# Normalising stages of a two-layer network, unrolled over sixteen batches with deeper buffers and a new split of the copies

**Trace summary.** One profiled execution on the slowest core, in us unless ns is written; L12 is line 12 of the kernel. 1 busy time (PEld: TensorE's weight loads), 2 busy tenths in 40 slices (PEclk: granted clock), 3 DMA queues, 4 the chain that ended last, 5 costly groups with the idle time before them and its releaser, 6 DMA issues. The chain is left out here.

```text
span 1920.2 us, 28801 instructions
## 1 busy us (share of the span) xinstructions
PE 1432.1 (75%) x8462; PEld 1174.9 (61%) x8462; DVE 1163.3 (61%) x2466; ACT 746.6 (39%) x1181; POOL 532.3 (28%) x854
## 2 busy tenths in 40 slices
PE   4577999997462499999999533487999994177776
PEld 3466788886241388888888423385888883145554
DVE  4622588887366555444444267522688886588886
ACT  2412455553241133333333122222555552077765
POOL 1100155566111311111110256200255665011111
PEclk7678999998696599999999755587999997588988
DMA  6432022222472133344441587343122221112221
GB/s 194 139 89 76 17 67 73 61 70 66 140 229 84 46 113 115 120 121 122 127 127 42 157 241 243 118 132 121 35 73 60 71 74 49 34 57 74 83 89 58
DMA packets 152117, 192.42 MB, mean 100 GB/s; under 512 B 11737, under 2 KB 103417, under 8 KB 152061
## 3 DMA queue, kind: packets, MB, share of 16 engines
q1 hardware_dynamic: 118061, 129.16, 22.7%
q10 hardware_dynamic: 24784, 34.24, 6.0%
q0 software_dynamic: 9216, 28.32, 4.9%
HBM read 125.63 MB, written 66.06 MB: 100 GB/s over the span
## 5 line engine op out<-in xcount | busy, mean ns | idle before, releaser
L724 PE MATMUL g_y<-L_z,L_pt 128*128 128x192 f32 x1024 | 195.8, 335 | 1.5 <-ACT L_pt L937 0.5
L724 PEld LDWEIGHTS g_y<-L_z,L_pt 128*128 128x128 f32 x1024 | 165.6, 192 | 6.8 <-ACT L_pt L937 6.8
L882 POOL TENSOR_TENSOR L_xr<-L_xr,L_lnb 128x192 f32<-128x192 f32 x128 | 105.6, 853 | 204.5 <-DMA L_xr<-x 108.5
L1221 POOL DMA_INDIRECT x_xin<-xn_rows,x_index x64 | 64.2, 1003 | 298.2 <-PE ex_t L1235 150.5
L929 ACT ACTIVATE L_e<-g_s,L_nm 128x512 f32<-128x512 f32 x128 | 88.0, 687 | 78.7 <-DVE L_nm L770 77.5
L692 PE MATMUL g_z<-L_kw,L_xnT 96*128 96x192 f32 x512 | 96.8, 344 | 26.1 <-DVE L_v L800 26.1
L692 PEld LDWEIGHTS g_z<-L_kw,L_xnT 96*128 96x128 f32 x512 | 87.1, 198 | 38.2 <-DVE L_v L800 38.2
L1315 DVE TENSOR_TENSOR x_mid<-ex_g,x_sig 128x480 f32<-128x480 f32 (+1 forms) x48 | 31.4, 654 | 122.5 <-ACT x_sig L1390 122.5
L770 DVE TENSOR_REDUCE L_nm<-g_s 128x1 f32<-128x512 f32 x128 | 87.5, 684 | 25.4 <-PE g_s L701 24.6
L779 DVE SCALAR_TENSOR_TENSOR L_p<-L_e,L_rl,L_adj 128x512 f32<-128x512 f32 x128 | 99.1, 774 | 4.7 <-DVE L_rl L777 0.3
L1368 ACT ACTIVATE x_xh<-ex_t 128x480 fp32r<-128x480 f32 x64 | 36.6, 572 | 160.1 <-PE ex_t L1235 151.8
(11 more groups left out here) (273 smaller groups left out, 3791.9 us busy)
## 6 DMA issues: line engine op xcount, KB each, us to landing
xn_rows<-L_xnT SPq DMA_DIRECT2D x48, 384.0 KB, 3.7
L_xnT<-xn_rows SPq DMA_DIRECT2D x48, 384.0 KB, 3.4
y_slots<-x_yo ACTq DMA_DIRECT2D x64, 240.0 KB, 2.4
x<-L_y SPq DMA_DIRECT2D x32, 384.0 KB, 2.7
L_xa<-in_x SPq DMA_DIRECT2D x16, 384.0 KB, 4.0
L_raw<-xn_rows SPq DMA_DIRECT2D x16, 384.0 KB, 3.4
L_xr<-in_x SPq DMA_DIRECT2D x16, 384.0 KB, 3.8
L_xa<-x SPq DMA_DIRECT2D x16, 384.0 KB, 4.1
```

Of the source, the lines that this page charges most:

```text
L724: last = nc.tensor.matmul(out, pt[k % 2][:, P * c:P * c + P], z[q][:, c, :], start=False, stop=(c == NK - 1))
L882: last = nc.gpsimd.tensor_tensor(v_, v_, gain(s.lnb), ALU.add)
```

**Timings so far.**

| | before |
|---|---|
| median time | 1924.47 us |
| the profiled execution's own time | 1922.03 us |
| its span | 1920.2 us |
| PE (TensorE matmul) busy | 1432.1 us, 75% |
| DVE (VectorE) busy | 1163.3 us, 61% |
| ACT (ScalarE) busy | 746.6 us, 39% |
| POOL (GpSimd) busy | 532.3 us, 28% |
| granted TensorE clock, mean | 0.854 of full speed |
| DMA, whole span | 192.42 MB, 100 GB/s |

**Task.**

```python
def _ln_c(v, eps=1e-06):            # over the 512 nodes
    m = jnp.mean(v, axis=1, keepdims=True); s = jnp.var(v, axis=1, keepdims=True)
    return (v - m) / jnp.sqrt(s + eps)
x = x + _L0_conv_ref(_ln_c(x), ...)          # stage n0 normalises for this
t = _to_tokens(x)                            # 3072 tokens of 512
t = t + _L0_ffn_ref(_ln_t(t), Wr, Wg, Wu, Wd)   # stage n1 normalises for this, and forms xf @ Wr.T
x = _from_tokens(t, x)
x = x + _L1_conv_ref(_ln_c(x), ...)
t = _to_tokens(x)
t = t + _L1_ffn_ref(_ln_t(t), w_up, w_down)
```

**Change tried.** Both stages are written out batch by batch, with constants in the waits. Four slabs are loaded ahead into four buffers, and the load of slab b+4 is issued after the stores of batch b. Normalised rows go to four buffers, raw rows to three; a store is issued in two halves, and the raw stores move from ScalarE's queue to SyncE's. Stage n0 has three PSUM tiles for turned slabs, n1 has two. The seven-instruction statistics (two bn_stats and five small ones) become two bn_stats, two bn_aggr and one addition. In n0 ScalarE copies the turned-back nodes out of PSUM in place of VectorE. In n1 VectorE copies them, two batches behind the statistics, into two buffers, and the logits three batches behind.

```diff
+def since(eng, sem, n):
+
+    if n > 0:
+        eng.wait_ge(sem, n)
+
+
+def stats_of(nc, s, step, rows, q, eps):
+
+
+    nc.vector.bn_stats(s.bst[0:HALF, 0, :], rows[0])
+    step(nc.vector.bn_stats(s.bst[0:HALF, 1, :], rows[1]))
+    nc.vector.bn_aggr(s.mv[0:HALF, q, 0, :], s.bst[0:HALF, 0, :])
+    step(nc.vector.bn_aggr(s.mv[0:HALF, q, 1, :], s.bst[0:HALF, 1, :]))
+    return nc.vector.tensor_scalar(s.vt[0:HALF, q, :], s.mv[0:HALF, q, :, 1], eps, None, ALU.add)
+
+
+def root(nc, s, q):
+
+    return nc.gpsimd.tensor_tensor(s.rs[0:HALF, q, :], s.vt[0:HALF, q, :], s.mhalf[0:HALF, :], ALU.pow)
+
+
+def shift(nc, s, q):
+
+    return nc.vector.scalar_tensor_tensor(out=s.nm[0:HALF, q, :], in0=s.mv[0:HALF, q, :, 0], scalar=-1.0,
+                                          in1=s.rs[0:HALF, q, :], op0=ALU.mult, op1=ALU.mult)
+
+
...
     route = keep is not None
+    D = 2 if route else 3
     with ExitStack() as ctx:
         (xa_in, sent, kept, slab_turned, stats_done, var_done, rstd_done, shift_done, xn_done, xn_turned,
          nodes_sb, logits_done, logits_sb, raw_done) = s.sems(
             tag,
...
+            "xa_in*4 sent*4 kept*3 slab_turned stats_done var_done rstd_done shift_done xn_done "
             "xn_turned nodes_sb logits_done logits_sb raw_done")
-        xa, xnT, raw = [s.xa0, s.xa1], [s.xnT0, s.xnT1], [s.raw0, s.raw1]
...
+        xa = [s.xa0, s.xa1, s.xr0, s.xr1]
+        xn = pairs(halves_of(s.xnT0, s.xnT1) + [t[0:HALF, :] for t in (s.e0, s.e1, s.p0, s.p1)])
+        raw = pairs(halves_of(s.raw0, s.raw1) + [t[0:HALF, :] for t in (s.pt0, s.pt1)])
+        na = [s.na, s.sqr]
+        psx = [ctx.enter_context(nc.psum_tensor(f"{tag}_psx{q}", [P, 2, 512], F32)) for q in range(D)]
         psa = ctx.enter_context(nc.psum_tensor(f"{tag}_psa", [P, 2, 512], F32))
...
+        psl = ctx.enter_context(nc.psum_tensor(f"{tag}_psl", [P, 512], F32)) if route else None
         with nc.Block() as block:
             @block.sync
             def _(sp):
...
-                        sp.wait_ge(slab_turned, free(b + 2, 2))
...
-                turns(sp, turn)
...
+                def load(b):
+                    since(sp, slab_turned, b - 3)
+                    sp.dma_start(xa[b % 4][:, :, :], src[b]).then_inc(xa_in[b % 4], 16)
+                for b in range(4):
+                    load(b)
+                for b in range(B):
+                    if route:
+                        sp.wait_ge(raw_done, b + 1)
+                        for h in range(2):
+                            sp.dma_start(keep[b][:, h, :], raw[b % 3][h]).then_inc(kept[b % 3], 16)
+                    sp.wait_ge(xn_done, b + 1)
+                    for h in range(2):
+                        sp.dma_start(xn_rows[b][:, h, :], xn[b % 4][h]).then_inc(sent[b % 4], 16)
+                    if b + 4 < B:
+                        load(b + 4)
+                for z in range(4):
+                    sp.wait_ge(sent[z], B // 4 * 32)
+                for z in range(3) if route else ():
+                    sp.wait_ge(kept[z], len(range(z, B, 3)) * 32)
             @block.tensor
             def _(pe):
...
+                def turn_slab(b):
+                    pe.wait_ge(xa_in[b % 4], (b // 4 + 1) * 16)
+                    since(pe, xn_done, b - D + 1)
+                    if route:
+                        since(pe, raw_done, b - D + 1)
+                    for h in range(2):
+                        for k in range(NK):
+                            last = nc.tensor.transpose(psx[b % D][0:HALF, h, P * k:P * k + P],
+                                                       xa[b % 4][:, k, HALF * h:HALF * h + HALF], s.ident[:, :])
+                    last.then_inc(slab_turned, 1)
+                def logits(b):
+                    pe.wait_ge(nodes_sb, b + 1)
+                    since(pe, logits_sb, b)
+                    for k in range(NK):
+                        last = nc.tensor.matmul(psl[0:E, 0:CT], s.wr[:, k, :], na[b % 2][:, k, :],
+                                                start=(k == 0), stop=(k == NK - 1))
+                    last.then_inc(logits_done, 1)
+                def turn_back(b):
+                    pe.wait_ge(xn_done, b + 1)
+                    since(pe, nodes_sb, b)
+                    for k in range(NK):
                         for h in range(2):
...
-                turns(pe, turn)
+                            c0 = CT * (k % 2) + HALF * h
+                            last = nc.tensor.transpose(psa[:, k // 2, c0:c0 + HALF], xn[b % 4][h][:, P * k:P * k + P],
+                                                       s.ident[0:HALF, 0:HALF])
+                    last.then_inc(xn_turned, 1)
+                for b in range(D):
+                    turn_slab(b)
+                for b in range(B):
+                    if route and b > 0:
+                        logits(b - 1)
+                    turn_back(b)
+                    if b + D < B:
+                        turn_slab(b + D)
+                if route:
+                    logits(B - 1)
             @block.vector
             def _(dve):
...
                 step = Chain(dve, stats_done)
...
-                        node_stats(nc, s, step, 1 - q, eps).then_inc(var_done, 1)
...
-                        minus_mean(nc, s, dve, rstd_done, shift_done, b + 1, 1 - q)
...
-                        nc.vector.tensor_copy(dst, psa[:, :, 0:2 * CT]).then_inc(nodes_sb, 1)
...
-                        minus_mean(nc, s, dve, rstd_done, shift_done, b + 1, 1 - q)
...
-                turns(dve, turn)
+                def copy_nodes(b):
+                    dve.wait_ge(xn_turned, b + 1)
+                    since(dve, logits_done, b - 1)
+                    nc.vector.tensor_copy(na[b % 2][:, :, :].rearrange("p (a k) x -> p a (k x)", a=2),
+                                          psa[:, :, 0:2 * CT]).then_inc(nodes_sb, 1)
+                def copy_logits(b):
+                    dve.wait_ge(logits_done, b + 1)
+                    nc.vector.tensor_copy(s.logits[:, b * CT:b * CT + CT], psl[0:E, 0:CT]).then_inc(logits_sb, 1)
+                def take_shift(b):
+                    dve.wait_ge(rstd_done, b + 1)
+                    shift(nc, s, b % 2).then_inc(shift_done, 1)
+                def statistics(b):
+                    dve.wait_ge(slab_turned, b + 1)
+                    stats_of(nc, s, step, [psx[b % D][0:HALF, h, :] for h in range(2)], b % 2,
+                             eps).then_inc(var_done, 1)
+                for b in range(B + 3):
+                    if route and 0 <= b - 2 < B:
+                        copy_nodes(b - 2)
+                    if 0 <= b - 1 < B:
+                        take_shift(b - 1)
+                    if b < B:
+                        statistics(b)
+                    if route and 0 <= b - 3 < B:
+                        copy_logits(b - 3)
             @block.gpsimd
             def _(pool):
...
-                with pool.Fori(0, B // 2) as i:
...
+                for b in range(B):
+                    pool.wait_ge(var_done, b + 1)
+                    since(pool, xn_done, b - 1)
+                    root(nc, s, b % 2).then_inc(rstd_done, 1)
             @block.scalar
             def _(act):
...
                 if prefetch:
                     prefetch(act)
-                with act.Fori(0, B // 2) as i:
...
-                            nc.scalar.activation(raw[q][0:HALF, :, :], psx[q][0:HALF, :, :],
-                                                 ACT.Copy).then_inc(raw_done, 1)
...
-                        act.wait_ge(sent[q], dma_free(i))
...
-                            act.dma_start(keep[b], raw[q][0:HALF, :, :]).then_inc(kept[q], 16)
...
+                def keep_raw(b):
+                    act.wait_ge(var_done, b + 1)
+                    since(act, kept[b % 3], b // 3 * 32)
+                    for h in range(2):
+                        last = nc.scalar.activation(raw[b % 3][h], psx[b % D][0:HALF, h, :], ACT.Copy)
+                    last.then_inc(raw_done, 1)
+                def apply_norm(b):
+                    act.wait_ge(shift_done, b + 1)
+                    since(act, xn_turned, b - 3)
+                    since(act, sent[b % 4], b // 4 * 32)
+                    for h in range(2):
+                        last = nc.scalar.activation(xn[b % 4][h], psx[b % D][0:HALF, h, :], ACT.Identity,
+                                                    bias=s.nm[0:HALF, b % 2, h:h + 1], scale=s.rs[0:HALF, b % 2, h:h + 1])
+                    last.then_inc(xn_done, 1)
+                def copy_nodes(b):
+                    act.wait_ge(xn_turned, b + 1)
+                    nc.scalar.activation(
+                        s.shared[:, b * (NK * CT):(b + 1) * (NK * CT)].rearrange("p (a x) -> p a x", a=2),
+                        psa[:, :, 0:2 * CT], ACT.Copy).then_inc(nodes_sb, 1)
+                for b in range(B + 1):
+                    if route and b < B:
+                        keep_raw(b)
+                    if b < B:
```

(59 more changed lines are left out.)

**Estimate beforehand.** The batch-to-batch chain through double buffers was taken to bind both stages. Savings of 22 us (n0) and 10 us (n1), 1 us for semaphores and 2 us for collisions were written as 1924 - 33 + 2, about 1892 us; range 1878 to 1906.

**After the run.** The kernel needs nearly the same time, 0.47% less.

The changed kernel took 1913.06 us, the kernel before 1922.35 us in the same measurement: a ratio of 0.9953, 95% interval 0.9942 to 0.9964. It is faster by half a per cent, and 1892 us with a range of 1878 to 1906 us had been forecast. One of the six executions of the kernel before took 3712 us and does not enter the ratio.

A forecast was written before the change was run, and what follows sets the result against it.

The forecast's parts named there:

- VectorE's chain with GpSimd: In n0, two bn_stats, combined statistics, then variance to shift would bind: about 3.0 us a batch instead of 4.75, saving 22.
- The step from the variance to the shift: In n0, the part of VectorE's chain during which GpSimd takes the root, put at 1.05 us a batch.
- the forecast end at 71 us: n0, with about 3.0 us a batch and slower first slabs, should end near 71 instead of 93 us.
- the slow first slabs: At the start of n0, first slabs are slower because they compete with the weights; no separate size given.
- the circle shift, ScalarE, turning back, node copy: In n1, the new cycle from shift to next shift, with two ScalarE passes, was put at about 4.0 us a batch.
- full clock for the turning back: In n1's cycle, turning back takes 1.54 us, counted as about 0.9 us at full clock.
- The transfers: In n1, DMA needs 0.70 x 93 = 65 us, 4.07 a batch, pressing as hard; 4.5 us a batch expected, saving 10.
- The way to the slower side: Loads behind waiting stores on SyncE's queue: n1 at 6 us a batch, no n0 gain, 1940 us; slower had chance 0.04.
- 1 us back for semaphores: Over the whole kernel, more semaphores to clear would cost 1 us of the 32 us saved.
- transfers that collide: Over the whole kernel, colliding transfers would add 2 us to the forecast time.

The follow-up runs named there:

- function of before: The changed kernel with n1 alone running the normalising function of the kernel before, n0 as changed; measured 1895.25 us, ratio 0.9859 to the kernel before.

**Why the prediction was wrong.**

The main cause: the stage that makes the router's logits (n1) became slower, 110.0 us against 93.9, and gave back more than half of the 28 us that the other stage (n0) gained. The logits have a single PSUM tile, as they had before, but VectorE now empties it only after the statistics of a later batch. So TensorE has to wait for the tile in every batch, and with that wait its clock fell. With a second tile, and nothing else changed, that stage took 67.3 us and the kernel 1868.86 us instead of 1913.06. Emptying the single tile earlier was not tried, so what the order alone is worth stays open.

- **n0: right in kind, too cautious in size.** The prediction said that VectorE's chain with GpSimd would set the pace at 3.0 us a batch and save 22 us; 28.0 us were saved. The trace shows the chain setting the pace in twelve of the fifteen steps from shift to shift, at 2.63 to 2.68 us. The step from the variance to the shift was priced at 1.05 us and took 0.97; the statistics, from their first instruction to the variance, took 1.59 us (16.09 to 17.68 us), as priced. In the other three steps VectorE waited for a slab to be turned, and one of them, behind a late load, took 5.77 us. The mean of all fifteen is 2.97 us, so that the forecast 3.0 came out on the average is in part luck: a shorter chain and waits that were not counted made up for each other. The term that was too large is what the forecast end at 71 us leaves beside the sixteen batches, for the slow first slabs: some 15 us, where the trace has some 10 (57.7 less 16 times 2.97 us). ScalarE also loaded its table once in n0 instead of eight times at 1.28 us, which the prediction did not mention.

- **n1: the step that failed.** The prediction took the circle shift, ScalarE, turning back, node copy, about 4.0 us, for the longest in n1. A second circle is longer. TensorE's order is product of batch b-1, turning back of b; the product must wait until the logits of batch b-2 are copied out of their only tile; and VectorE, now written to run the logits copy three batches behind, does that at the end of its turn, after the node copy, the shift and the statistics of a later batch. Product, turning back, node copy, shift, statistics and logits copy therefore all stand in one row, 5.40 us at full clock, longer than the 5.15 us or so of before. The wait stood in the diff, `since(pe, logits_sb, b)`. With the second tile the pace fell to 3.46 us, and the circle that the prediction had priced at 4.0 became the one that binds.

- **The clock made it a loss.** In the circle TensorE waited up to 2.3 us for the logits copy, in fifteen of sixteen batches. The granted clock was 1.00 from 488 to 500 us, with that wait already there, and about 0.75 from 500 to 572 us. That is a mix, within each batch, of the two levels of 1.2 and 2.4 GHz: the product, the first work after the wait, took 2.72 us instead of 1.46, while the turning of a slab, the last work before the next wait, took 1.04 us as at full clock. A batch took up to 7.1 us. With twelve useless transposes in each gap the clock was 1.00 from 500 to 550 us, the batch took 5.41 us and the stage 94.5 us. So 15.5 us of the 42.7 us that separate 110.0 from 67.3 are clock, and the other 27.2 us the circle itself. The prediction had counted with full clock for the turning back and never asked what a longer wait would do to it. The Trainium skill (TensorE: Matmul & The Clock Gate, Part 1: The HAM clock gate) says that the throttled state is the default and that activity releases it; the run with the added transposes agrees, 1.00 against 0.75.

- **The transfers: too dear.** The prediction took the DMA share of n1, 0.70, times its 93 us as 65 us of work, 4.07 us a batch, and set the pace at 4.5 us for that. With two logit tiles a batch took 3.46 us, and over 40 us of the stage the transfers ran at 328 GB/s and a share of 0.99. The 18.9 MB of the stage are 58 us at that rate, an estimate of 3.6 us a batch, close to the pace. In the changed kernel this error did not show, as the other circle set the pace.

- **The way to the slower side that was named was not the one that came.** The prediction feared SyncE's queue, which now carries every load and store of the two stages. With the raw stores back on ScalarE's queue the kernel took 1912.88 us, the same. The Trainium skill (Trainium Kernel Development and Optimization, Key Constraints) says that transfers issued from different engines' queues run on the same 16 DMA engines, and that using several saves only issue time. No run here shows it, because in the changed n1 the engines did not wait for these stores; what moved was a raw store's landing, 2.3 us after its issue instead of 3.8 us.

- **The stages between.** They took 405.3 us instead of 401.8, though the diff does not touch them. Part is seen: from the first to the second batch of the first graph convolution the trace has 21.54 us at a clock of 0.71 against 19.40 us at 0.78. Why the clock fell differently there was not tested. In the four experiments the same stretch took 401.5 to 405.3 us, and n0, though its code was the same, 56.8 to 61.1 us. Where n0 was longer the stretch behind it was mostly shorter: the two together took 462.1 to 463.7 us in all five kernels with the changed n0, against 487.5 us before. So 24 to 25 us is a steadier figure for what the changed n0 is worth than the 28.0 us of the one stage.

- **The sum itself.** The prediction's own terms, 22 and 10 us saved, 1 us back for semaphores and 2 us for transfers that collide, leave 1895 us of 1924, not 1892; the 1 us was taken off in place of added. No run measured these two small terms, and neither figure comes near 1913 us.

**What to carry to other kernels.**

Deepening buffers helps as far as the shallowest one on a circle. For each tile that stays single, write down who must free it, and in the program order of that engine count everything that stands before the freeing instruction; a copy put "a few batches behind" can stand on the path if it frees a single tile. When a pipeline waits in a circle through TensorE, price the products at both clock levels, and when a share of DMA time is turned into a bound, remember that it came out too high here, 65 us against 58.

**What the runs showed of the hardware.**

- Added work made a stage faster: twelve transposes a batch, 168 in all, shortened n1 from 110.0 to 94.5 us, because TensorE's granted clock was 1.00 in the middle of the stage (500 to 550 us) instead of about 0.75.
- The DMA share does not grow in step with the bytes. In n1 a share of 0.80 went with 230 GB/s (function of before, 495 to 550 us), and 0.99 with 328 GB/s (two logit tiles); from the first, full use would have been 288 GB/s.
- The root on GpSimd began 0.25 us after the variance instruction's start in the changed n0 (17.68 to 17.93 us) and 0.33 to 0.42 us after it before (18.87 to 19.20 and 15.54 to 15.96 us). Whether the constant waits account for that was not tested.
